# Storing the query parts once, and moving small work of the opening and one gate, in an adaLN block with attention and a mixture of experts

### What does this kernel compute?

```python
h = _layernorm(x) * (1 + ca) + sa
x = x + ga * attention(h)                 # causal, 16 heads of 8
h = _layernorm(x) * (1 + cb) + sb
logits = h.mean(axis=1) @ gate_w.T + gate_b
top 2 of 4 experts by logits, weighted by softmax(logits)
x = x + gb * sum over the two of weight * encoder_layer(h)
```

### Which lines change?

Each part of q is stored to memory once, without the copies, and a stack load reads it three times: a load is now three transfers for `qstk` and three for `kstk` instead of one and one. The scratch of k is laid out with the copy index first. In the opening, the stores of the second half of unit 0 (`scr1`) follow the load of the second stack directly, the first stack's load goes from tick 4 to tick 12, the normalisation `no1` goes behind `mx0`, the projection of v with its placing and the constants of the gate come earlier, and the last subtraction for k of unit 1 (`k2`) with its stores (`scrk`) goes into body 0. The third gate (of batch element 2) goes from ticks 12 to 14 of body 3 to ticks 1 to 5 of body 4.

```diff
 OPENING_PLACES = {
-    "stk1": (4, 1), "stk0": (4, 2), "ln1s": (8, 3), "ln1a": (9, 1), "nm1": (9, 1), "no1": (9, 3),
-    "off0": (11, 3), "stk2": (12, 1), "hT-": (12, 2), "hT": (12, 2), "v-": (13, 0), "v": (13, 0),
-    "q": (13, 2), "vp0": (13, 3), "vp1": (14, 3), "vp2": (15, 1), "k": (14, 2), "q2": (15, 0), "scrq": (15, 1),
-    "k2": (15, 2), "scrk": (15, 3),
+    "stk1": (4, 1), "stk0": (12, 0), "ln1s": (8, 3), "ln1a": (9, 1), "nm1": (9, 1), "no1": (11, 3),
+    "mx0": (11, 2), "off0": (11, 3), "stk2": (12, 1), "v-": (11, 3), "v": (11, 3), "vp0": (12, 3), "vp1": (13, 3),
+    "vp2": (14, 3), "hT-": (12, 2), "hT": (12, 2), "q": (13, 2), "k": (14, 2), "q2": (15, 0), "scrq": (15, 1),
 }
-OPENING_ITEMS = [(8, 0, "warm1"), (11, 3, "warm2"), (12, 2, "stk3"), (14, 0, "loadA"), (14, 0, "warm1"), (15, 1, "warm1")]
+OPENING_ITEMS = [(4, 1, "scr1"), (8, 0, "warm1"), (11, 3, "warm2"), (12, 2, "stk3"), (13, 0, "warm1"), (14, 0, "loadA"),
+                 (15, 1, "warm1")]
+OPENING_LATER = {"k2": (0, 0), "scrk": (0, 1)}
+GATE_LATER = {"gsum": (1, 3), "gate": (2, 2), "rank": (3, 2), "pick": (4, 2), "sel": (5, 0)}
...
             items = [i for i in items if i[2] not in ("stk3", "loadA")]
-        self.items = sorted(items, key=lambda i: (i[0], i[1]))
+        self.items = [(t, c, name, self) for t, c, name in items]
...
 
+def pass_on(src, dst, places):
+
+    src.items = [i for i in src.items if i[2] not in places]
+    dst.items += [(*places[name], name, src) for name in places]
+
+
 BODIES = [Body(u) for u in range(-2, NU + 1)]
+pass_on(BODIES[1], BODIES[2], OPENING_LATER)
+pass_on(BODIES[5], BODIES[6], GATE_LATER)
+for body in BODIES:
+    body.items.sort(key=lambda i: (i[0], i[1]))
...
                 slot_step(b, tick, slot)
-                for t, c, name in b.items:
+                for t, c, name, of in b.items:
                     if (t, c) == (tick, slot):
-                        item(b, name)
+                        item(of, name)
...
 
-        scratch = [2, P, PARTS, PARTS, S]
-        q_dram = nc.dram_tensor("q_scratch", scratch, BF16).ap()
-        k_dram = nc.dram_tensor("k_scratch", scratch, BF16).ap()
+        q_dram = nc.dram_tensor("q_scratch", [2, P, PARTS, S], BF16).ap()
+        k_dram = nc.dram_tensor("k_scratch", [2, PARTS, P, PARTS, S], BF16).ap()
...
 
-        q_rows = q_dram.rearrange("w (gp j sub d) a i n -> w gp sub (d a i) j n", gp=2, j=NJ, sub=2)
-        k_rows = k_dram.rearrange("w (gp j sub d) a i n -> w gp sub (d a i) j n", gp=2, j=NJ, sub=2)
+        q_rows = q_dram.rearrange("w (gp j sub d) i n -> w gp sub (d i) j n", gp=2, j=NJ, sub=2)
+        k_rows = k_dram.rearrange("w a (gp j sub d) i n -> w a gp sub (d i) j n", gp=2, j=NJ, sub=2)
+        BLOCK = HD * PARTS
...
 
-        LOADS = {"qa": 2, "a_out": 3, "const": 5, "scr": 2 * PARTS}
+        LOADS = {"qa": 2, "a_out": 3, "const": 5, "scr": 2 * PARTS, "stk": 2 * PARTS}
...
                     sp.wait_ge(scr_out, (v + 1) * LOADS["scr"] * DMA)
-                for dst, src in ((qstk, q_rows), (kstk, k_rows)):
-                    sp.dma_start(dst[0:KROWS, NJ * g:NJ * g + NJ, :], src[v % 2, g // 2, g % 2]).then_inc(stk_in[g], DMA)
+                heads = slice(NJ * g, NJ * g + NJ)
+                for a in range(PARTS):
+                    rows = slice(a * BLOCK, (a + 1) * BLOCK)
+                    sp.dma_start(qstk[rows, heads, :], q_rows[v % 2, g // 2, g % 2]).then_inc(stk_in[g], DMA)
+                    sp.dma_start(kstk[rows, heads, :], k_rows[v % 2, a, g // 2, g % 2]).then_inc(stk_in[g], DMA)
 
             def store_parts(b, name, dram, parts):
 
                 v = b.u + 2
                 for g in range(NQ):
-                    wait(sp, stk_in[g], (v - 1) * 2 * DMA)
+                    wait(sp, stk_in[g], (v - 1) * LOADS["stk"] * DMA)
                 for i in range(PARTS):
                     if i == 0:
                         evicted(sp, b.u, name)
                     else:
                         sp.wait_ge((part_ready if i == 1 else split)[name], v + 1)
-                    dst = dram[v % 2, :, :, i, :] if name == "q" else dram[v % 2, :, i, :, :]
-                    sp.dma_start(dst, parts[:, i, :].unsqueeze(1).to_broadcast([P, PARTS, S])).then_inc(scr_out, DMA)
+                    if name == "q":
+                        sp.dma_start(dram[v % 2, :, i, :], parts[:, i, :]).then_inc(scr_out, DMA)
+                    else:
+                        sp.dma_start(dram[v % 2, i], parts[:, i, :].unsqueeze(1).to_broadcast([P, PARTS, S]))\
+                          .then_inc(scr_out, DMA)
...
                                 sp.wait_ge((part_ready if i == 1 else split)[name], 1)
-                        dst = dram[0, half, :, i, :] if name == "q" else dram[0, half, i, :, :]
-                        sp.dma_start(dst, parts[half, i, :].unsqueeze(1).to_broadcast([P // 2, PARTS, S]))\
-                          .then_inc(first_out if gp == 0 else scr_out, DMA)
+                        done = first_out if gp == 0 else scr_out
+                        if name == "q":
+                            sp.dma_start(dram[0, half, i, :], parts[half, i, :]).then_inc(done, DMA)
+                        else:
+                            sp.dma_start(dram[0, i, half], parts[half, i, :].unsqueeze(1).to_broadcast([P // 2, PARTS, S]))\
+                              .then_inc(done, DMA)
...
                     load_stack(u + 1, int(name[3]))
-                    if u < 0 and name == "stk0":
-                        store_first_parts(1)
+                elif name == "scr1":
+                    store_first_parts(1)
...
                 elif t == 0 and c == 0:
-                    pe.wait_ge(stk_in[g], (v + 1) * 2 * DMA)
+                    pe.wait_ge(stk_in[g], (v + 1) * LOADS["stk"] * DMA)
...
                         pe.wait_ge(kones_made, 1)
-                        pe.wait_ge(stk_in[0], 2 * DMA)
+                        pe.wait_ge(stk_in[0], LOADS["stk"] * DMA)
...
                          .then_inc(heads_made, 1)
-                elif u == -1 and name == "vp2":
+                elif u == -1 and name == "off0":
                     gate_constants()
                 elif name in ("O0", "O1"):
                     i = int(name[1])

...
```

### What did one profiled run look like?

The page is one execution under the profiler, slowest core; times in us unless marked ns, Lnnn a source line. Parts: engine busy times, 40 slices in busy tenths (PEclk is TensorE's granted clock), DMA queues, the critical chain, the costliest instruction groups (busy, mean ns, idle before and its releaser), DMA issues.

```text
span 721.5 us, 12995 instructions
## 1 busy us (share of the span) xinstructions
PE 676.1 (94%) x4218; PEld 291.2 (40%) x4218; DVE 523.1 (73%) x1444; ACT 470.3 (65%) x999; POOL 295.0 (41%) x653
## 2 busy tenths in 40 slices
PE   6789998899999999999999999999999999999995
PEld 3334454454543422434334344343433433433344
DVE  5556776777798689777876876886887687688125
ACT  2246766676675586695676677668678666666742
POOL 7433336234271171172453436418236244342444
PEclk9979999999997999999999999999999999999999
DMA  2772532827437226424415325323361532122010
GB/s 81 188 212 68 184 91 82 247 61 216 105 115 186 61 85 192 133 70 129 135 47 166 99 83 175 91 83 110 89 180 35 166 89 66 35 69 69 2 55 16
DMA packets 81787, 78.76 MB, mean 109 GB/s; under 512 B 6580, under 2 KB 78388, under 8 KB 81720
## 3 DMA queue, kind: packets, MB, share of 16 engines
q1 hardware_dynamic: 81618, 77.90, 37.7%
q10 hardware_dynamic: 102, 0.02, 0.0%
HBM read 44.81 MB, written 32.52 MB: 107 GB/s over the span
## 4 chain that ended last, share of the span: by engine, by line
PE 78%; ACT 6%; DVE 6%; issue 3%; POOL 3%; DMA 2%; SPq 1%; POOLq 0%; DVEq 0%; ACTq 0%
PE pv_ps L1041 22%; PE shared L997 18%; PE st_ps L1015 18%; PE shared L1080 6%; PE shared L1091 4%; ACT probs L829 3%; PE shared L1084 3%; DVE neg_max L1283 2%; PE shared L1074 2%; PE shared L1068 1%; PE st_ps L1018 1%; ACT att_u L840 1%; DVE masked L1280 1%; DMA k_scratch<-k_parts 1%; SPq L532 1%
## 5 line engine op out<-in xcount | busy, mean ns | idle before, releaser
L829 ACT ACTIVATE probs<-st_ps 128x512 f32<-128x512 f32 (+3 forms) x768 | 372.4, 545 | 144.4 <-PE st_ps L1015 99.7
L1283 DVE TENSOR_REDUCE neg_max<-shared 128x1 f32<-128x512 f32 x512 | 327.4, 682 | 76.1 <-PE shared L997 72.2
L1015 PE MATMUL st_ps<-qstk,kstk 75*128 75x512 bf16 (+3 forms) x768 | 259.9, 358 | 14.1 <-ACT probs L829 13.0
L997 PE MATMUL shared<-kstk,qstk 72*128 72x512 bf16 (+3 forms) x752 | 242.0, 360 | 7.2 <-DVE neg_max L1280 2.3
L1041 PE MATMUL pv_ps<-probs,vpad 128*32 128x512 f32 (+3 forms) x1536 | 186.7, 559 | 0.7 <-ACT probs L829 0.7
L1280 DVE CUSTOM_DVE_ANT_0 masked<-shared,mask_q 128x128 bf16<-128x128 f32 (+3 forms) x256 | 114.1, 486 | 44.0 <-PE shared L997 42.1
L997 PEld LDWEIGHTS shared<-kstk,qstk 72*128 72x128 bf16 x752 | 71.9, 98 | 167.9 <-DVE neg_max L1283 71.7
L1015 PEld LDWEIGHTS st_ps<-qstk,kstk 75*128 75x128 bf16 x768 | 75.1, 99 | 89.4 <-ACT probs L829 38.1
L667 POOL CAST max_cols<-neg_max 128x16 bf16<-128x16 f32 x48 | 9.4, 196 | 143.9 <-DVE neg_max L1283 88.5
L1041 PEld LDWEIGHTS pv_ps<-probs,vpad 128*32 128x32 f32 x1536 | 30.4, 108 | 64.8 <-ACT probs L829 34.7
L1018 PE MATMUL st_ps<-mask_k,id_b 128*128 128x128 bf16 x256 | 55.5, 223 | 0.0
(11 more groups left out here) (183 smaller groups left out, 664.2 us busy)
## 6 DMA issues: line engine op xcount, KB each, us to landing
qstk<-q_scratch SPq DMA_DIRECT2D x48, 288.0 KB
kstk<-k_scratch SPq DMA_DIRECT2D x48, 288.0 KB
q_scratch<-q_parts SPq DMA_DIRECT2D x33, 384.0 KB, 3.9
k_scratch<-k_parts SPq DMA_DIRECT2D x33, 384.0 KB, 4.6
w_post<-in_w_exp SPq DMA_DIRECT2D x8, 579.5 KB, 4.9
rows_post<-in_rows_exp SPq DMA_DIRECT2D x8, 384.0 KB, 3.4
w_in<-in_w_exp SPq DMA_DIRECT2D x8, 193.0 KB, 3.1
q_scratch<-q_parts SPq DMA_DIRECT2D x6, 192.0 KB, 4.1
```

The source lines that it names most:

```text
L829: nc.scalar.activation(probs[:, tick % PBUF, slot, lo:S], st_ps[:, (NJ * tick + slot) % RING, lo:S], ACT.Exp, scale=SCALE).then_inc(exp_do ...
L997: nc.tensor.matmul(dst[:, 0:keys], qstk[0:KROWS, h, t * P:(t + 1) * P], kstk[0:KROWS, h, 0:keys], start=True, stop=True).then_inc(s_full, 1)
L1015: ins = nc.tensor.matmul(st_ps[:, i % RING, lo:S], kstk[0:KALL, h, key * P:(key + 1) * P], qstk[0:KALL, h, lo:S], start=True, stop=(b.step ...
L1283: ins = v.tensor_reduce(found, scores, AX.X, ALU.max, negate=True)
```

### What were the times without the change?

| | before |
|---|---|
| median of 3 runs | 721.29 us (719.57 to 721.91) |
| profiled execution: its time, its span | 723.26 us, 721.5 us |
| TensorE matmul busy | 676.1 us (94%) |
| DVE busy | 523.1 us (73%) |
| ScalarE busy | 470.3 us (65%) |
| GpSimd busy | 295.0 us (41%) |
| DMA | 78.76 MB, mean 109 GB/s; written to memory 32.52 MB |
| mean granted TensorE clock | 0.984 |

### What happened to the run time?

The edit saved 0.73% of the run time.

| | before | changed |
|---|---|---|
| median | 721.26 us (12 runs) | 716.03 us (12 runs, 712.89 to 721.08) |
| ratio | | 0.9927, 95% interval 0.9901 to 0.9953 |
| mean granted TensorE clock of the runs | 0.9882 (77 runs, those beside the experiments below) | 0.9927 (12 runs, 0.985 to 0.999) |
| profiled execution: its time, its span, its clock | 723.26 us, 721.5 us, 0.984 | 721.08 us, 719.1 us, 0.985 |
| written to memory | 32.52 MB | 23.08 MB |

The kernel became 0.73% faster. The profiled execution of the changed kernel is the longest of its 12 runs and has, with one other, the lowest clock, so its span fell by 2.4 us where the medians lie 5.2 us apart.

The account below looks back on a forecast made before the run. TensorE was taken to bound nearly the whole span, with gains where it waits in the opening and fourth body: 721.3 - 3 - 1.2 - 2 = 715.1 us. The prediction was 715.0 us, range 708.5 to 720.5.

Parts of the forecast that it names:

- The opening: 3 us forecast: Start of the kernel, before full attention: full attention was expected to start about 3 us earlier.
- two moves as the carriers: Opening: second-half stores issued before the first stack's load, and the k subtraction (1.12 us) moved behind the row maxima.
- the counter-cost: Opening: six issues per stack load, some 0.4 us each; strongest way to slower, about 724 us; slower given 0.09.
- later units gain nothing from it: After the opening: later units' stores and reads are hidden behind TensorE, so q's smaller writes give nothing.
- The fourth body: 1.2 us forecast: End of the fourth body, around 225 us: moving the third gate's small DVE operations was counted as 1.2 us.
- the saving of 1.5 us: Fourth body: taking the gate's DVE chain out saves about 1.5 us; putting it back later costs 0.3.
- The clock: 2 us forecast: Clock falls at 40 to 60 and 225 to 235 us may shrink with shorter waits: 2 us together, all or nothing possible.
- the price: In each of the two clock falls, about 10 us at the lower level costs about 5 us.

### Why was the prediction right, and which of its terms were off?

The main cause of the measured outcome is the moved small work of the opening, taken together. The forecast was 715.0 us (708.5 to 720.5, faster), the measured median 716.03 us against 721.26. At equal granted clock (by one fit of span against mean granted clock over 188 runs of all kernels) the change is worth 2.5 us, of which the opening's moves are 2.1 us. Another 2.4 us are less time at the lower clock: its mean rose from 0.9882 to 0.9927, and in the fit 0.01 of clock goes with 5.4 us. What raised the clock is shown only in part (below).

**The opening: 3 us forecast, 2.1 us measured at equal clock.** With the gate put back but the opening moved, the kernel took 716.94 us; with the old storage of q but the opening moved, 717.63; with the opening left as it was and only the gate, or only q's storage, changed, 719.50 and 720.68. So, clock included, the opening's moves are worth 3.0 us with q stored once (ratios 0.9947 and 0.9989) and 2.5 us with three copies (0.9953 and 0.9987), each with an uncertainty of about that size; at equal clock it is 0.3 to 0.4. The waits agree: TensorE waited 1.37 to 1.39 us for the row maxima of the second group in the three traces with the old opening, and 0 to 0.56 us in the eight traces with moves. The prediction named two moves as the carriers, the stores ahead of the first stack's load and the subtraction for k behind the maxima. That is the step that was too narrow: the stores alone removed the wait, but no move is needed for that. At equal clock it cost 0.2 us to put the subtraction back, 0.1 to put the projection of v back and 0.2 to put the stores back, each within its error of 0.3 to 0.4; the stores alone gave 0.7 us. These are prices at equal clock. In the medians putting the subtraction back cost 2.1 us (718.12 us), with a mean clock of 0.9899 instead of 0.9927, and whether that clock is its doing these runs do not settle. GpSimd began to split these maxima at 42.72 us before; with the subtraction back at 39.59, with v back at 41.84, with the stores back at 40.83. Several moves shorten the same wait; beneath it lies the landing of the third stack, which TensorE waited for until 40.97 us before and until 40.05 to 43.32 us in the seven traces with moves and no filling matmuls. The constants of the gate (1.02 us of DVE among these maxima before, from 39.48 us) and the order of the first maxima were not tried by themselves.

**The stack loads in six transfers: named as the counter-cost, and none was measured.** The second stack was expected up to 1 us late. TensorE waited 0.62 us for it before and not at all in the changed kernel. The wait that grew is the one for the third stack, to 3.65 us in the profiled execution and to 1.78 us in another trace with the same opening and the same loads. That the six transfers did this is not shown: with q in three copies again, two transfers a stack and the opening's moves kept, the wait was 1.80 us and ended at 42.24 us, and with the stores alone moved it was 1.97 us and ended at 41.05, where four other traces with six transfers and the stores or the small work moved have it end at 40.05 to 41.21 us. Nor did undoing the storage gain anything: the first part of the second unit's q was then waited for 1.91 us instead of 0.88, which fits stores of q three times as large. At equal clock q's storage was worth 0.3 us with an error of 0.3, and alone it changed nothing that was measured (720.68 us, ratio 0.9965 to 1.0013). That later units gain nothing from it was right: behind the fourth body the traces of before and after stay within 0.2 us of each other for 425 us.

**The fourth body: 1.2 us forecast, 0.1 us measured, with an error of 0.3.** Moving the gate alone gave 719.50 us (ratio 0.9960 to 1.0015). The traces put it a little higher: where the clock did not fall, the stretch from the turning in tick 13 of body 3 to the one in tick 5 of body 4 took 26.58 and 26.59 us with the gate in its old place (three traces) and 25.6 to 26.1 us with it moved (three traces), so 0.5 to 0.9 us. The mis-sized step is the saving of 1.5 us for the waits that TensorE showed at 225 and 227 us. These (0.91 and 0.40 us for VectorE) went, but ScalarE stood just behind: in the changed kernel TensorE waits 0.24, 0.17 and 0.86 us for it in the same stretch. Most of what that stretch had too much before, 30.27 us against 26.59, was the clock, 3.7 us.

**The clock: 2 us forecast, 2.4 us measured.** The direction and size held, the price did not: 10 us at the lower level were put at 5 us, and cost 3.7 us in the fourth body. By the fit, 537 / (2 x 716) = 0.37 us are lost for each us at the lower level, as a mean over the places where it fell. The Trainium skill, "TensorE: Matmul & The Clock Gate", section "HAM oscillation — how this bites in real kernels", puts the penalty at the throttled time times (1 - 1.2/2.4), one half; here the mean is less, 0.37, and the measurement decides. It is not one price, though: with the gate moved, falls of 3.4 us (two traces) and 6.8 us (two traces) made the stretch of the fourth body 1.6 to 1.9 and 3.1 to 3.2 us longer than the mean of the three traces without a fall, close to one half. That fewer waits mean a higher clock is only partly shown: four filling matmuls in the wait for the third stack went with a mean clock of 0.9955 instead of 0.9927, with an error of 0.001 in each mean, and no better ratio. In the opening the traces agree with it: in the eight in which TensorE waited 1.8 to 3.7 us for the third stack and the maxima together the clock fell between 35 and 60 us, in the three in which it waited 0 to 1.5 us it did not, though two of these had had their fall earlier, at 15 to 25 us. In the fourth body they don't: behind the same two waits for VectorE the clock fell in the kernel before and in none of three other traces. The same program fell at different lengths from run to run (0.985 to 0.999 for the changed kernel). And the opening's moves raised the mean clock clearly only with q stored once (0.9927; with q in three copies 0.9887, as before): over the five kernels that have most or all of these moves and q stored once, without the filling matmuls, the mean is 0.9920 (51 runs), over the four other changed kernels, which lack one of the two or both, 0.9891 (48 runs), each with an error of 0.0005. So the new storage, which gives nothing alone, seems to have a part in the gain of the clock. Why the two are needed together stays open.

### What carries over to other kernels?

Where several small works stand before one wait, moving one of them shows little and putting one back costs little; judge them as a group, and look for the transfer that lies beneath. Where the granted clock varies between runs, fit the times against it before explaining a difference of half a per cent: the one pair of traces here shows half of the gain, 2.4 of 5.2 us. But keep the clock as a result of its own, since a change can act through it: the storage of q was worth 0.3 us at equal clock and 1.6 us in the medians, though neither is clear of its uncertainty. And when a wait is taken out, look at what the engine will wait for next, as ScalarE behind VectorE here.

### What did the runs show of the hardware?

Loading a stack in six transfers of 96 KB instead of two of 288 KB was no clear loss. In the changed kernel, with loads of three stacks in the queue:

```profile
34.00:36.00 2.00, 1.12 (x6) 0.33 (x5) 1.93 (x9) 1.26 (x2) 0.01 (x1) 1.00 0.90 144
36.00:38.00 2.00, 2.00 (x7) 1.00 (x8) 1.35 (x7) 0.80 (x2) 1.38 (x2) 1.00 0.87 127
```

And with the stores alone moved, where the same three stacks are loaded in two transfers each:

```profile
34.00:36.00 2.00, 1.94 (x9) 0.74 (x8) 1.25 (x5) 1.27 (x2) 0.61 (x1) 1.00 0.75 207
36.00:38.00 2.00, 2.00 (x8) 0.66 (x7) 1.94 (x9) 1.40 (x3) 0.83 (x3) 1.00 0.83 192
```

That is 127 to 144 GB/s against 192 to 207, but most of the gap belongs to this one execution: over the same 4 us four other traces with six transfers moved 155 to 185 GB/s, and the other one with two transfers 172 to 193. The Trainium skill, "DMA: Bandwidth & Descriptors", section "Bandwidth", advises to batch transfers, from transfers issued from GpSimd; these, issued from SyncE, lean the same way and don't settle it. A stack loaded by itself, from about 53 us on, took about 4 us from first issue to last byte either way.

A fall of the clock early in the opening came with a wait. In the three traces in which it fell at 15 to 25 us, TensorE had just waited 1.64 to 1.70 us for VectorE; in the other eight it had waited 0.6 us at most there, and the clock held.
